# A rebuilt similarity stage, attentions in two halves, and products of zeros in the waits of a fused four-layer decoder

## The edit

1. `s1` (Similarity): the two LayerNorms in a row are computed from one set of statistics, with the inverse root of var*(1+eps)+eps*eps; the once-normalised residual is computed beside it. The two halves of xnT are written by ScalarE and VectorE. Pairs are made and rectified in halves of 512 columns with three buffers instead of two; batch 3 is rectified on VectorE; the key spreads of batches 1 to 3 go from VectorE to GpSimd. The queries and values of `a1` are computed inside `s1`. The pair sums go to bank 7 and are laid out j-major.
2. `a1`, `x2`, `a3`: maximum, subtraction, exponential, transposes, weighing and scaling run in two halves of the heads in separate banks; the products of residual and biases move ahead of the transposes.
3. Fold units: none in `a1.scores` any more; later units move up, and `x3.start` gets two (8 and 9). The ring bookings follow.
4. Products of zeros are added in `s1`, `a1`, `x2`, `m2`, `f2`'s and `x3`'s LayerNorm, `a3` and `q3`.

```diff
-        self.idle = {2: (4, 1, 2), 3: (3, 1, 2)}.get(r, (0, 0, 0))
+        self.idle = {1: (2, 2, 3), 2: (3, 2, 2), 3: (3, 2, 2)}.get(r, (0, 0, 0))
+        self.NP = 1 if r == 0 else 2
...
-        g.warm(pe, self.idle[0], 0)
-        pe.wait_ge(s["exped"], r + 1)
...
+            self.add_tensor(pe)
+            g.warm(pe, self.idle[0], 4)
+            self.turn_tensor(pe, 0)
+            self.turn_tensor(pe, 1)
+            g.warm(pe, self.idle[1], 2)
...
# Similarity.vector
-        self.lna.vector(v)
-        self.lnb.vector(v)
+        v.tensor_scalar(g.ln_ve[:, :], g.ln_mv[:, 1:2], 1.0 + E, E * E, ALU.mult, ALU.add).then_inc(g.ln["aggr"], 1)
+        v.tensor_scalar(self.ve[:, :], g.ln_mv[:, 1:2], E, None, ALU.add).then_inc(s["residual"], 1)
...
+            for ih in range(2):
+                v.tensor_tensor(self.pair[b % 3][:, ih, :, :], ...)
+                if b == 3:
+                    v.tensor_scalar(x, x, vec[:, 4:5], 0.0, ALU.add, ALU.max).then_inc(s["pairs"], 1)
+        self.spread_key(v, 0).then_inc(g.at["k_spread"], 1)
+        g.a1.spread_values(v)
...
# Similarity.tensor
         g.a1.keys_tensor(pe)
+        pe.wait_ge(s["kept"], 1)
+        g.a1.queries_tensor(pe)
+        g.warm(pe, 4, 3)
         middle(0)
+        g.a1.values_tensor(pe)
         pe.wait_ge(s["spread"], 1)
-        for b in range(1, BT):
+        middle(1)
+        for b in range(2, BT):
+            third(b - 2)
             middle(b)
-            third(b - 1)
+        third(BT - 2)
         third(BT - 1)
-        g.a1.values_tensor(pe)
...
-        "s1.start": ("x3", 0, 2), "a1.scores": ("x3", 2, 3), "f1.start": ("x3", 3, 4), "x2.start": ("x3", 4, 5),
-        "x2.scores": ("x3", 5, 6), "m2.start": ("x3", 6, 7), "m2.gates": ("x3", 7, 8), "f2.start": ("x3", 8, 9),
-        "x3.start": ("x3", 9, 10)}
+        "s1.first": ("x3", 0, 1), "s1.second": ("x3", 1, 2), "f1.start": ("x3", 2, 3), "x2.start": ("x3", 3, 4),
+        "x2.scores": ("x3", 4, 5), "m2.start": ("x3", 5, 6), "m2.gates": ("x3", 6, 7), "f2.start": ("x3", 7, 8),
+        "x3.start": ("x3", 8, 10)}
```

More of the change, by code:

```diff
@@ L280, in mask_tensor @@
         pe.wait_ge(*self.masked)
-        for n in range(0, self.SW, 512):
-            mm = pe.matmul(self.psS[:, n:n + 512], self.g.identb[:, :], self.mask.unsqueeze(1).to_broadcast([P, 512 // S, S]),
+        for ps in self.psS:
+            mm = pe.matmul(ps, self.g.identb[:, :], self.mask.unsqueeze(1).to_broadcast([P, self.PW // S, S]),
                            start=not self.late, stop=self.late)
-        if self.late:
-            mm.then_inc(self.s["scored"], 1)
+            if self.late:
+                mm.then_inc(self.s["scored"], 1)
@@ new lines, in queries_tensor, with scores_tensor @@
+    def queries_tensor(self, pe):
+        g, w, bias, R = self.g, self.w, self.bias, self.R
+        for m in range(self.FC):
+            pairs = [(w["q"][:, c, m * R:(m + 1) * R], g.xnT[:, c, :]) for c in range(2)]
+            if "q" in bias:
+                pairs.append((bias["q"][0:1, m * R:(m + 1) * R], g.ones[0:1, 0:P]))
+            mm = accumulate(pe, g.PS[0:R, 0, m * P:(m + 1) * P], pairs)
+        mm.then_inc(self.s["queries"], 1)
+    def scores_tensor(self, pe):
+        g, s = self.g, self.s
+        pe.wait_ge(s["q_kept"], self.r + 1)
+        W = self.HPC * S
+        if self.late:
+            for h, ps in enumerate(self.psS):
+                for b in range(BT):
+                    if h == 0:
+                        pe.wait_ge(*((s["k_spread"], self.k_spreads + 1) if b == 0 else (g.s1.s["spread"], 1 + b)))
+                    pe.matmul(ps[b * S:(b + 1) * S, :], self.qT[:, 0, b * S:(b + 1) * S],
+                              self.Kbd[:, 0, b, h * self.PW:(h + 1) * self.PW], start=True, stop=False)
+            return
+        for m in range(self.FC):
+            pe.wait_ge(s["k_spread"], self.k_spreads + 1 + (m if self.by_part else 0))
+            ps = self.psS[0][:, m * W:(m + 1) * W] if self.NP == 1 else self.psS[m]
+            for b in range(BT):
+                mm = pe.matmul(ps[b * S:(b + 1) * S, :], self.qT[:, m, b * S:(b + 1) * S], self.Kbd[:, m, b, :],
+                               start=False, stop=self.NP == 2 or m == self.FC - 1)
+            if self.NP == 2:
+                mm.then_inc(s["scored"], 1)
+        if self.NP == 1:
+            mm.then_inc(s["scored"], 1)
@@ new lines, in add_tensor, with turn_tensor @@
+    def add_tensor(self, pe):
+        g, w, bias, R = self.g, self.w, self.bias, self.R
+        g.carry(pe, self.total, self.kept, self.resid)
+        if "v" in bias:
+            pe.matmul(self.total, bias["v"][0:R, 0:1].to_broadcast([R, P]), w["o"][0:R, 0, :], start=False, stop=False)
+        if "o" in bias:
+            pe.matmul(self.total, g.ones[0:1, 0:P], bias["o"][0:1, :], start=False, stop=False)
+    def turn_tensor(self, pe, h):
+        pe.wait_ge(self.s["exped"], self.first + h + 1)
+        for c in range(self.PW // P):
+            at = h * self.PW + c * P
+            mm = pe.transpose(self.psT[h][:, c * P:(c + 1) * P], self.sc[:, at:at + P], self.g.ident)
+        mm.then_inc(self.s["turned"], 1)
@@ L287, in tensor, with weigh_tensor @@
+    def weigh_tensor(self, pe, h):
+        pe.wait_ge(self.s["p_kept"], self.first + h + 1)
+        V, n = 4 * self.HD, self.PW // P
+        for b in range(BT):
+            for c in range(n):
+                k = h * n + c
+                mm = pe.matmul(self.g.PS[b * S:(b + 1) * S, 2 if h else 5, c * V:(c + 1) * V], self.PT[:, k, b * S:(b + 1) * S],
+                               self.Vbd[:, b, k * V:(k + 1) * V], start=True, stop=True)
+        mm.then_inc(self.s["weighed"], 1)
     def tensor(self, pe):
-        g, s, r, w, bias = self.g, self.s, self.r, self.w, self.bias
+        g, s, r, w = self.g, self.s, self.r, self.w
@@ L295, in tensor @@
             self.values_tensor(pe, (0,))
[L296 to L310, removed]
-        if not self.late:
-            self.mask_tensor(pe)
[L313 to L322, removed]
+        if not self.late:
+            g.feed.wait(pe, self.group)
+            pe.wait_ge(g.ln["ready"], self.turns)
+            if self.r == 3:
+                self.keys_tensor(pe)
+            self.queries_tensor(pe)
+            if self.r == 3:
+                self.values_tensor(pe, (0,))
+            self.mask_tensor(pe)
@@ L336, in tensor @@
[L336 to L341, removed]
-        pe.wait_ge(s["v_spread"], 2 * r + 2)
[L343 to L347, removed]
@@ L348, in tensor @@
-        mm.then_inc(s["weighed"], 1)
+        if self.NP == 1:
+            self.turn_tensor(pe, 0)
+            self.add_tensor(pe)
+        else:
+            self.add_tensor(pe)
+            g.warm(pe, self.idle[0], 4)
+            self.turn_tensor(pe, 0)
+            self.turn_tensor(pe, 1)
+            g.warm(pe, self.idle[1], 2)
+        pe.wait_ge(s["v_spread"], 2 * r + 2)
+        for h in range(self.NP):
+            self.weigh_tensor(pe, h)
         if self.r == 0:
             g.f0.prepare_tensor(pe, 0)
-        g.warm(pe, self.idle[2], 0)
@@ L352, in tensor @@
-        pe.wait_ge(s["normed"], r + 1)
-        for m in range(FC):
[L354 to L360, removed]
+        g.warm(pe, self.idle[2], 4)
@@ new lines, in tensor @@
+        if self.NP == 1:
+            pe.wait_ge(s["normed"], 1)
+            for m in range(FC):
+                mm = pe.transpose(g.PS[0:R, 0, m * P:(m + 1) * P], self.ao[:, m * R:(m + 1) * R], g.ident)
+            mm.then_inc(s["o_turned"], 1)
+            pe.wait_ge(s["o_kept"], 1)
+            for m in range(FC):
+                mm = pe.matmul(self.total, self.aoT[:, m, :], w["o"][0:R, m, :], start=False, stop=(m == FC - 1))
+            mm.then_inc(s["projected"], 1)
+            return
@@ L377, in scalar @@
             g.a0.softplus_scalar(a)
[L378 to L386, removed]
+        if not self.own:
+            g.fill_scalar(a, self.group + ".scores")
+        for h in range(self.NP):
+            a.wait_ge(s["shifted"], self.first + h + 1)
+            part = self.sc[:, h * self.PW:(h + 1) * self.PW]
+            a.activation(part, part, ACT.Exp).then_inc(s["exped"], 1)
+        n = self.PW // P
+        for h in range(self.NP):
+            a.wait_ge(s["turned"], self.first + h + 1)
+            a.activation(self.PT[:, h * n:(h + 1) * n, :].rearrange("p c n -> p (c n)"), self.psT[h],
+                         ACT.Copy).then_inc(s["p_kept"], 1)
+        if self.NP == 1:
+            a.wait_ge(s["o_turned"], 1)
+            a.activation(self.aoT.rearrange("p c n -> p (c n)"), g.PS[0:R, 0, 0:FC * P], ACT.Copy).then_inc(s["o_kept"], 1)
             for k in range(3):
                 g.f0.prepare_scalar(a, k)
+            return
+        for m in range(FC):
+            a.wait_ge(s["o_turned"], self.o_parts + m + 1)
+            a.activation(self.aoT[:, m, :], g.PS[0:R, 1 + 2 * m, 0:P], ACT.Copy).then_inc(s["o_kept"], 1)
     def spread_keys(self, v, batches):
```

(117 more changed lines are left out.)

117 lines of the change are left out of this document (67 added, 50 removed).

## What the kernel has to compute

```python
def _L1_attn_ref(x, gamma, beta, W1, b1, W2, b2, W3, b3, Wqkv, bqkv, Wout, bout):
    mu, var = mean(x), var(x)
    xn = (x - mu) * rsqrt(var + 1e-5) * gamma + beta
    h = xn @ W1.T                                          # 128 wide
    pair = relu(h[:, :, None, :] - h[:, None, :, :] + b1)  # 32 x 32 pairs of tokens
    pair = relu(pair @ W2.T + b2)                          # 64 wide
    sim = pair @ W3.T + b3
    # mask from the top 3 of each row of sim (off the diagonal),
    # then softmax attention of 32 heads, 2 wide, over 32 tokens, with biases
...
x = x + _L1_attn_ref(_layernorm(x, axis=-1), ...)   # x is normalised once more inside
x = x + _L1_ffn_ref(_layernorm(x, axis=-1), ...)    # f1: 8 experts, 512 wide
x = x + _L2_xattn_ref(...)                          # x2: 16 heads, 16 wide
x = x + _L2_attn_ref(...)                           # m2
x = x + _L2_ffn_ref(...)                            # f2
x = x + _L3_xattn_ref(...)                          # x3: latent attention
x = x + _L3_attn_ref(...)                           # a3: 16 heads, 16 wide
x = x + _L3_ffn_ref(...)                            # q3
```

## Baseline

| what | us |
|---|---|
| time, median of 2 runs (lowest, highest) | 339.67 (337.15, 342.18) |
| the profiled execution, its own time | 339.66 |
| span of its slowest core (of the 8: 325.5 to 337.8) | 337.8 |
| TensorE busy | 298.4 (88%) |
| VectorE busy | 160.7 (48%) |
| ScalarE busy | 117.5 (35%) |
| GpSimd busy | 40.6 (12%) |
| TensorE's share of the chain that ended last | 69% |
| mean granted clock, slowest core | 0.95 |

### One profiled run, no edit

The page is one execution under the profiler, slowest core; times in us unless marked ns, Lnnn a source line. Parts: engine busy times, 40 slices in busy tenths (PEclk is TensorE's granted clock), DMA queues, the critical chain, the costliest instruction groups (busy, mean ns, idle before and its releaser), DMA issues.

```text
span 337.8 us, 4866 instructions; the slowest of 8 cores (325.5 to 337.8 us)
## 1 busy us (share of the span) xinstructions
PE 298.4 (88%) x1836; PEld 200.9 (59%) x1844; DVE 160.7 (48%) x383; ACT 117.5 (35%) x278; POOL 40.6 (12%) x57
## 2 busy tenths in 40 slices
PE   5888569999999699799999999887999988998973
PEld 2465349698667324564556675575677766776621
DVE  2587602278782575324141303223797224735474
ACT  2127212114682461312435132242332235840321
POOL 1344991000000200000000000011000000002010
PEclk9999969999999679956999999999999999999998
DMA  6998996148600889906796833950478700000000
GB/s 143 295 317 175 238 261 218 62 109 230 167 2 1 246 187 317 356 20 193 241 292 214 272 150 118 325 174 2 112 241 281 256 0 0 3 0 2 0 3 16
DMA packets 20144, 52.68 MB, mean 156 GB/s; under 512 B 3414, under 2 KB 5816, under 8 KB 19512
## 3 DMA queue, kind: packets, MB, share of 16 engines
q1 hardware_dynamic: 19816, 52.00, 51.4%
q10 hardware_dynamic: 304, 0.36, 0.7%
HBM read 52.22 MB, written 0.13 MB: 155 GB/s over the span
## 4 chain that ended last, share of the span: by engine, by line
PE 69%; DVE 10%; SPq 7%; DMA 6%; ACT 3%; issue 3%; POOL 1%; DVEq 0%; ACTq 0%
PE PS L449 26%; PE PS L1399 8%; DMA ring_fold<-in_x1down 6%; SPq L90 6%; PE PS L857 3%; PE PS L1051 2%; PE PS L1057 2%; PE PS L981 2%; PE PS L944 2%; PE PS L1037 2%; PE PS L1392 2%; PE PS L813 2%; PE PS L1261 2%; PE PS L346 1%; PE PS L1268 1%
## 5 line engine op out<-in xcount | busy, mean ns | idle before, releaser
L449 PE MATMUL PS<-ring_stream,xnT 128*128 128x352 f32 (+1 forms) x136 | 54.4, 544 | 0.0
L449 PEld LDWEIGHTS PS<-ring_stream,xnT 128*128 128x128 f32 x136 | 26.3, 197 | 19.7 <-issue 13.4
L152 POOL TENSOR_TENSOR ln_rstd<-ln_var_eps,consts 128x1 f32<-128x1 f32 x13 | 7.2, 551 | 221.7 <-DVE ln_var_eps L133 192.9
L1399 PE MATMUL PS<-ring_stream,at_PT 128*128 128x256 f32 (+1 forms) x118 | 28.0, 379 | 0.0
L1517 DVE SCALAR_TENSOR_TENSOR f_h<-PS,f_p,f_sg 128x176 f32<-128x176 f32 (+1 forms) x24 | 11.7, 515 | 33.4 <-PE PS L449 33.3
L1865 PE MATMUL PS<-zeros 128*128 128x512 bf16 x69 | 20.3, 403 | 3.1 <-DVE zeros L2080 1.2
L1399 PEld LDWEIGHTS PS<-ring_stream,at_PT 128*128 128x128 f32 (+1 forms) x118 | 21.3, 190 | 2.3
L1436 ACT ACTIVATE f_sg<-PS 128x352 f32<-128x352 f32 (+1 forms) x17 | 9.0, 527 | 32.5 <-PE PS L449 28.8
L128 DVE BATCH_NORM_STATS2 ln_stats<-PS 128x6 f32<-128x256 f32 x10 | 4.3, 432 | 30.2 <-PE PS L1057 12.6
L813 PE MATMUL PS<-ring_fold 128*64 128x256 f32 x64 | 10.9, 446 | 6.1 <-DMA ring_fold<-in_x1down 5.7
L1443 ACT ACTIVATE at_PT<-PS 128x256 f32<-128x256 f32 (+1 forms) x17 | 8.2, 484 | 22.6 <-PE PS L1392 22.6
(11 more groups left out here) (315 smaller groups left out, 561.8 us busy)
## 6 DMA issues: line engine op xcount, KB each, us to landing
ring_stream<-in_f1stream SPq DMA_DIRECT2D x24, 512.0 KB, 5.1
ring_stream<-in_f2stream SPq DMA_DIRECT2D x18, 352.0 KB, 4.1
ring_stream<-in_x1wide SPq DMA_DIRECT2D x8, 448.0 KB, 4.3
ring_stream<-in_f2stream SPq DMA_DIRECT2D x9, 384.0 KB, 3.8
ring_fold<-in_x1down SPq DMA_DIRECT2D x4, 640.0 KB, 14.6
ring_fold<-in_x3down SPq DMA_DIRECT2D x8, 320.0 KB, 6.2
ring_wide<-in_x3wide SPq DMA_DIRECT2D x8, 320.0 KB, 8.2
ring_fold<-in_x3narrow SPq DMA_DIRECT2D x8, 288.0 KB, 8.1
```

Source lines behind the costliest of these rows:

```text
L449: mm = pe.matmul(out, lhsT, rhs, start=(n == 0), stop=(n == len(pairs) - 1))
L1399: mm = pe.matmul(self.total, self.hT[0:cw, n % 2, i, :], w[0:cw, i * D:(i + 1) * D], start=False, stop=(n == self.N - 1 and i == len(self. ...
```

## Forecast, written ahead of the run

Bound by a chain of waits between small operations in `s1` and `a1`, by TensorE's products in the experts behind. 10 + 4 + 2.4 - 1.5 = 15 us takes 339.7 to about 325; predicted 325.5 us, range 318 to 334.

## On the chip

Run time went down by 3.5%.

With the change the kernel takes 328.54 us (median of 11 runs, 326.49 to 330.58). The kernel before, timed beside it, took 341.35 us (median of 10 runs, 337.15 to 344.17). The ratio is 0.9651 with a 95% interval of 0.9603 to 0.9699: faster by about 11.9 us. The ratio leaves out executions in which the cores of one die ran longer at a lower clock, so it gives a little less than the difference of the two medians, 12.8 us.

What follows compares the result with a forecast made beforehand.

Steps and rivals of the forecast that it cites:

- The moved fold unit: The fold unit moved to `x3.start` was booked as a cost of about 1.5 us.
- Up to the mask: In `s1`, one statistics pass, halved pairs and queries and values moved away save about 5.8 us in all.
- the pair pipeline: In `s1`, halves (about 1.2 us) and moved queries and values (about 2.5 us), booked where TensorE's own products bind.
- way to the other side: Clock falls later, inside `f1`, for longer (7.5 us); GpSimd key spreads delay the scores; near 343 us; slower: 0.04.
- From the mask to the end of `a1`: Mask's end to scaled output gains 2.6 us by halves and missing fold unit; bias products moved into a wait, about 1.8.
- The clock behind `a1`: Zero products filling the waits of `a1` return the work behind it to the higher clock: up to 7 us, counted 4.
- `x2` and `a3`: Halving these two stages gives about 1.2 us each, an estimate scaled from `a1`.

## Afterwards

### Why the prediction was right in the whole, and mis-sized in its largest term

The forecast was 325.5 us (318 to 334), a gain of 14.2 us; measured were 328.54 us and 11.9. (The forecast's own sum, 15 us off 339.7, comes to 324.7, and its terms add up to 15.1; the 0.8 us up to 325.5 has no term.) The main cause is the one that was named: the chain of small operations in the similarity stage and its attention became shorter (36.78 to 30.55 us on the median core), and behind it the experts `f1` no longer run their first part at the lower clock (56.69 to 52.58 us). Two experiments separate them. With the new zero products put into the old stages alone, `f1` fell to 52.58 us on six of eight cores while `s1` and `a1` stayed at 37.03 on the median core. With the zeros of these two stages taken out of the changed kernel, `s1` and `a1` stayed short, at 30.35, while `f1` returned to 56.53 and the ratio to the kernel before went from 0.9651 to 0.9785 (330.97 us).

That the whole came out near the forecast is in part luck. The collision told below took back 2.2 us, and with one wait added against it the kernel took 324.46 us. The moved fold unit cost more than was booked, but five of eight cores of the kernel before lost about as much in each of the same stages to a lower clock, so the cost hardly shows in the time.

Point by point:

- **Up to the mask: 5.8 us forecast, 2.8 measured** on the slowest core of either kernel (25.4 to 22.6 us from the first statistics). This is the term that was mis-sized. Its first part came true: the second LayerNorm's 2.1 us went, and the first pair product starts 4.81 us after the first statistics (108.92 to 113.73) instead of 7.02 (108.56 to 115.58 in the chain of the kernel before):

```profile
115.58 1.24 DVE s_pair L1314
```

The other 3.7 us (halved pairs, and queries and values moved out of the way) were booked by the pair pipeline, "where TensorE's own products bind", and only 0.6 came. TensorE's products did not bind. VectorE made three of the eight pair products in 2.4 us each instead of 0.68, because GpSimd made its key spreads at the same time, and ScalarE and TensorE waited for the pairs. With the same spreads held back until the pairs were made, `s1` and `a1` took 28.32 us instead of 30.55; with them on VectorE, 28.32 too. So the collision cost 2.23 us. Without it the gain up to the mask was 5.0 us (25.4 to 20.4), TensorE's work did bind, 2.3 us of the chain were products of zeros, and the values' products (1.93 us), which the forecast had counted as gone from this path, still stood on it, only earlier. The forecast mentioned GpSimd's spreads in its way to the other side only, as a delay of the scores and not of VectorE.
- **The clock inside `s1`: not booked.** In the kernel before it fell to 0.50 in `s1` on all eight cores; in the changed kernel it stayed at 1.00, and it did so in `s1` without the added zeros too. The old stages with the same zeros, on the two cores that stayed at 1.00 throughout, took 36.29 us. So of the 6.2 us, 5.7 are the rebuild at equal clock and zeros, and about 0.5 are the clock less the cost of the zeros.
- **From the mask to the end of `a1`: 2.6 and 1.8 us forecast, 4.0 measured** (12.0 to 8.0). The halves overlap: the exponential of the first half (132.99 to 133.62 us) runs while VectorE finds the maximum of the second, and the bias products run during the softmax. The fold unit that no longer stands between the scores and the softmax is part of this. In the kernel before, VectorE's subtraction ended at 136.47 us, and ScalarE came to the exponential at 137.05, behind two copies of that unit:

```profile
136.61 0.28 ACT fold_F L890
136.89 0.28 ACT x_Q L892
137.16 0.95 ACT at_sc L381
```

So its share is about 0.6 us by these rows, an estimate; no run moved it alone.
- **The clock behind `a1`: 4 us forecast, 4.1 measured** by the median of the cores (up to 4.8). Right in mechanism. The size was a choice between nothing and 7 us that no row fixed, so its fit is luck in part. The zeros are needed for it. They cost about 0.9 us in `s1` and `a1` themselves, by the one core that went through these stages without them at an unbroken clock, in 29.63 us. The forecast had no such cost.
- **`x2` and `a3`: 1.2 us each forecast, 1.64 and 0.43 measured.** Neither was tested alone; this is read from the chains of waits. In `x2` the halves pay. In `a3` TensorE's own queue is nearly full after the scores: the chain of waits of one core there holds the values' products (1.92 us), the residual and bias products (0.43 and 0.62) and three groups of zeros (0.75, 0.43 and 0.54), so the shorter operations of the other engines have little to free. Before, two groups of zeros stood in that stretch, with 0.65 and 0.22 us. So 0.85 us more of zeros stand on the chain of `a3` now, and no run took them out: whether they are needed there is open.
- **The moved fold unit: 1.5 us forecast, 2.4 measured**, against the shortest stages before, 1.57 in `x3` and 0.81 in `f2`. `x3` went from 29.08 to 30.65, and `f2` from 40.55 to 41.36. No run put the unit back, so the cause is read from rows: the unit that moved up into it has products that the last units lack (after its LayerNorm 0.59 and 1.04 us of fold products, before 0.84). The zeros that were added there are not the cause: without them `f2` took 41.31 us and `x3` 30.64. The median shows nothing of this, because in the kernel before `f2` took 41.5 us on five of eight cores and `x3` 30.7 us on five; one such core shows a granted clock of 0.96 in `f2` and 0.76 at the start of `x3`, where a core with 40.79 and 29.09 us has 1.00 in both. The changed kernel holds the clock there and pays with the fold unit instead.

The way to the other side, a clock that falls inside `f1` for longer, did not happen on any core of the changed kernel. Its milder form did in the old stages with the new zeros: on the two cores that kept the clock through `s1` and `a1` it fell in `f1` instead, which took 57.41 and 55.81 us, not more than before.

The collision in profile rows. On the changed kernel, pieces of the timeline from three narrow windows, VectorE and GpSimd in turn:

```profile
114.94 2.40 DVE L1438 TENSOR_TENSOR tgv<-at_ao 128x512 f32<-128x512 f32 x1
114.71 2.08 POOL L1329 TENSOR_TENSOR at_Kbd<-s_keys,consts 64x1024 f32<-64x1024 f32 x1 [1.20 <-ACT s_keys L1389]
...
117.27 2.39 DVE L1438 TENSOR_TENSOR tgv<-at_ao 128x512 f32<-128x512 f32 x1
116.76 2.35 POOL L1329 TENSOR_TENSOR at_Kbd<-s_keys,consts 64x1024 f32<-64x1024 f32 x1
...
119.58 2.40 DVE L1438 TENSOR_TENSOR tgv<-at_ao 128x512 f32<-128x512 f32 x1
119.08 2.35 POOL L1329 TENSOR_TENSOR at_Kbd<-s_keys,consts 64x1024 f32<-64x1024 f32 x1
```

Each time GpSimd starts 0.2 to 0.5 us ahead of VectorE, and VectorE's product ends about 0.55 us behind GpSimd's spread (117.34 behind 116.79, 119.66 behind 119.11, 121.98 behind 121.43). That is one after the other, not both at a lower rate: VectorE waits for the rest of GpSimd's instruction and then does its own. GpSimd waits as well: it took 2.08, 2.35 and 2.35 us where a spread without VectorE beside it takes 1.90. Both inputs of the pair product come from SBUF. The Trainium skill, on the page "SBUF — State Buffer", section "Who interferes with whom", says that a VectorE instruction with two SBUF inputs contends with a GpSimd instruction that reads SBUF, and that the one that issues first blocks the other fully. This case's traces agree from both sides: 2.40 us for a product of 0.68 behind GpSimd, and 2.75 us for a GpSimd spread of 1.90 behind VectorE. By that page an instruction of VectorE with at most one SBUF input, outside the modes that use two ports, is free of it; here the value spreads, with one input in PSUM, took 0.47 us beside GpSimd and without it.

### What to carry to other kernels

Before work is moved to GpSimd to relieve VectorE, look at what VectorE runs in that stretch: operations on it with two inputs in SBUF can pay nearly the whole length of each GpSimd instruction that reads SBUF, here 1.7 of 1.9 us, so start the moved work where VectorE waits or reads PSUM; here one added wait was worth 2.23 us. When a chain of small steps stands ahead of a stage that is bound by TensorE, look at the granted clock of both: the idle time of the chain was paid for in the next stage, and sixteen products of zeros in the waits of the two stages gave back 4 us for about 0.9. Which of the sixteen are needed was not tested; the clock in `s1` held without them. Compare stage lengths over all cores, since a stage whose clock falls on some cores only has two lengths, and its median can hide what a change costs.

### What the runs showed of the hardware that was not expected

- The alternation locks in: three GpSimd spreads slowed exactly three VectorE products, 2.40, 2.39 and 2.40 us, for GpSimd came first each time and neither engine overtook the other. With the other order, GpSimd lost 0.85 us once.
- The granted clock of one program differs by core. Without zeros in `s1` and `a1`, six of eight cores took 56.4 to 57.5 us for `f1` and two 53.4 to 53.5; with them all eight took 52.6. The same counts of zeros in the kernel before held the clock in `f1` on six of eight cores, and those six had fallen to 0.50 in `s1`; the two that stayed at 1.00 through `s1` and `a1` fell in `f1`.
- Zeros in `s1` and `a1` of the kernel before changed later stages as well: `f2` took 40.54 or 40.55 us on six cores and `x3` 29.07 to 29.09 on six, where without them three cores were below 41 us in `f2` and three at 29.1 in `x3`. Why is open.
